# A decoder block on one core: roots by Newton steps on VectorE, SiLU at the projections' copies, the key-value product one round behind the context

### Which function is being tuned?

```python
def _layernorm(x, axis=-1, eps=1e-05):
    return (x - mean(x)) / sqrt(var(x) + eps)

def mixer(x, ...):
    zxbcdt = x @ W_in
    z, xs, Bm, Cm = ...                       # widths 256, 256, 64, 64
    dt = softplus(zxbcdt[..., 640:] + dt_bias)
    decay = exp(-exp(A_log) * dt)
    angle = dt[..., None] * inv_freq          # rotates pairs of the state
    # h = decay * rotate(h, angle) + dt * B x ;  y = C h   (scan over tokens)
    y = ys + D_skip * xs
    y = y * silu(z)
    y = y * rsqrt(mean(y * y) + 1e-05) * norm_weight
    return y @ W_out

def xattn(q, ctx, ...):
    kp = ctx @ Wk + bk                        # 128 -> 8
    vp = ctx @ Wv + bv                        # 128 -> 8
    # 16 heads of queries against the one kp, vp

x = x + mixer(_layernorm(x))
x = x + xattn(_layernorm(x), ctx_1024)
x = x + ffn(_layernorm(x))
```

### Which lines change?

In the first block, `keep_projected` applies SiLU while it copies z out of PSUM, with the table loaded ahead of the projections; the three `gate_tokens` pieces go. The key-value product of context s - 1 is made in round s, behind the transposes of context s; each later step of that chain moves a round too, so there are B + 3 rounds. The angle arithmetic is split over rounds 3 to 8, and the sines run in round 8. In the mixer the three `roots` calls on ScalarE with their table loads go; VectorE makes 1/sqrt by a shifted-integer first guess and three Newton steps, each step waiting for the one before: in round 2 for the first block of rows, in round 5 and before round 7 for four mean squares and four variances together. GpSimd reads the roots from the new tile `NV`.

```diff
@@ first block
                 def keep_projected(b, c):
-                    nc.scalar.copy(Z[:, n, :], bank(ZX[c])[:, 0:DI])
+                    nc.scalar.activation(Z[:, n, :], bank(ZX[c])[:, 0:DI], ACT.Silu)
                     nc.scalar.copy(XS[:, n, :], bank(ZX[c])[:, DI:2 * DI]).then_inc(z_saved[c], 1)
-                def gate_tokens(k):
...
+                warm(ACT.Silu)
                 keep_xnT(0)
...
-                for s in range(B + 2):
+                for s in range(B + 3):
                     if s < B:
                         keep_ctxT(s, 1)
                         keep_ctxT(s, 3)
-                        keep_kv(s)
-                    if s >= 2:
-                        keep_stack(s - 2)
+                    if 1 <= s <= B:
+                        keep_kv(s - 1)
+                    if s >= 3:
+                        keep_stack(s - 3)
...
-                    if s == 3:
+                    if s == 4:
                         carry_decays()
-                    if s == 6:
+                    if s == B:
                         angles()
-                        warm(ACT.Silu)
-                    if s > 6:
-                        gate_tokens(s - 7)
                 warm(ACT.Exp)
@@ VectorE
-                    if 1 <= s <= B:
-                        read_keys(s - 1)
+                    if 2 <= s <= B + 1:
+                        read_keys(s - 2)
...
                     if s == 3:
                         keep_sums()
-                    if s == 4:
-                        reduce_angles()
-                    if s == 5:
-                        bound_angles()
-                    if s == 6:
-                        scale_wout()
-                    if s >= 2:
-                        keep_stack(s - 2)
+                        spread_angles()
+                    if 4 <= s <= B:
+                        reduce_angles(s - 4)
+                    if s >= 3:
+                        keep_stack(s - 3)
+                scale_wout()
@@ TensorE
-                for s in range(B + 2):
+                for s in range(B + 3):
                     if s < B:
                         for q in range(4):
                             turn_ctx(s, q)
                     if 1 <= s <= B:
-                        turn_kv(s - 1)
-                    if s < B:
-                        make_kv(s)
-                    if s == 2:
+                        make_kv(s - 1)
+                    if s == 3:
                         sum_decays()
-                    if s >= 2:
-                        turn_stack(s - 2)
+                    if 2 <= s <= B + 1:
+                        turn_kv(s - 2)
+                    if s >= 3:
+                        turn_stack(s - 3)
@@ mixer, GpSimd
                 def scale_block(r):
-                    pool.wait_ge(rms_made, r + 1)
+                    pool.wait_ge(roots_made, r + 1)
...
                 def normalise_block(r):
-                    pool.wait_ge(var_made, r + 1)
+                    pool.wait_ge(roots_made, r + 2)
@@ mixer, ScalarE
-                def roots(b):
-                    warm(ACT.Sqrt)
-                    if b in VARIANCES:
...
-                    nc.scalar.activation(rs[:, 2, 4 * r:4 * r + 4], rs[:, 1, 4 * r:4 * r + 4], ACT.Sqrt).then_inc(rms_made, 1)
...
-                    if b in SCALES:
-                        roots(b)
-                        if b < B - 2:
-                            warm(ACT.Exp)
                 second_part(0)
                 save_yt(B - 2)
                 save_state(B - 1)
+                warm(ACT.Sqrt)
                 square_y(B - 1)
@@ mixer, VectorE
+                def roots(k, n):
+                    val, inv, err = (NV[:, k, i, 0:n] for i in range(3))
+                    v(nc.vector.tensor_scalar(inv.bitcast(i32), val.bitcast(i32), 1, None, ALU.logical_shift_right))
+                    v(nc.vector.tensor_scalar(inv.bitcast(i32), inv.bitcast(i32), -1.0, RSQRT_SEED, ALU.mult, ALU.add))
+                    for step in range(3):
+                        v(nc.vector.scalar_tensor_tensor(err, inv, -0.5, val, ALU.mult, ALU.mult))
+                        v(nc.vector.tensor_tensor(err, err, inv, ALU.mult))
+                        v(nc.vector.scalar_tensor_tensor(inv, err, 1.5, inv, ALU.add, ALU.mult))
+                    dve.sem_inc(roots_made, 1)
...
-                    if b in SCALES:
-                        mean_square(SCALES[b])
+                    if b in (2, 5):
+                        mean_square(b // 3)
+                        roots(b // 3, 4 if b == 2 else 8)
                     gate_y(b)
-                    if b in VARIANCES:
-                        variances(VARIANCES[b])
+                    if b in (4, 6):
+                        variances(b // 2 - 2)
...
                 for b in range(1, B - 1):
                     body(b, b % 2)
+                mean_square(2)
+                roots(2, 8)
                 body(B - 1, 1, last=True)
```

More of the change, by code:

```diff
@@ L113 @@
 NORM_STEPS = 3
-GATE_AT = (0, 4, 10, 16)
 QUARTERS = 4
-VAR_AT, TURN_UNIT, VAR_DONE = 12, 57, 3 + 2 * 3
+VAR_AT, TURN_UNIT = 12, 57
 MID_E, MID_U, MID_DT, MID_CUM, K_STEPS = 2, 3, 11, 15, 3
@@ L222, in build @@
         warmth = sb("warmth", [P, 24])
+        NV = sb("NV", [P, 3, 3, 8])
         SCR = sb("SCR", [P, SCRATCH])
@@ L388, in build @@
             mid_vec, mid_act, cum_made = S_("mid_vec"), S_("mid_act"), S_("cum_made")
-            trig_arg, z_gated = S_("trig_arg"), S_("z_gated")
+            trig_arg = S_("trig_arg")
             XN, ZX, BCB, CTXB, KV, STACK = 0, (1, 2), (3, 7), (4, 5, 6, 4), (1, 2), (0, 3)
@@ L648, in keep_sums, with spread_angles, reduce_angles @@
                     assert m.k == MID_CUM
-                def reduce_angles():
+                def spread_angles():
                     m(nc.vector.tensor_tensor(ANG, bc(CUM[:, 0, :, :], 3, PAIRS), fr, ALU.mult))
[L652 to L660, removed]
+                def reduce_angles(k):
+                    if k == 0:
+                        m(nc.vector.tensor_scalar(TR, ANG, float(0.5 / np.pi), ROUND, ALU.mult, ALU.add))
+                        m(nc.vector.tensor_scalar(TR, TR, ROUND, None, ALU.subtract))
+                    if k == 1:
+                        m(nc.vector.scalar_tensor_tensor(T2, TR, -TWO_PI_HI, ANG, ALU.mult, ALU.add))
+                    if k == 2:
+                        m(nc.vector.scalar_tensor_tensor(T2, TR, -TWO_PI_LO, T2, ALU.mult, ALU.add))
+                    if k == 3:
+                        nc.vector.tensor_scalar(T2, T2, PI, -PI, ALU.min, ALU.max).then_inc(trig_arg, 1)
+                    if k == 4:
+                        dve.wait_ge(trig_arg, 1)
+                        nc.vector.scalar_tensor_tensor(TR, T2, -1.0, T2, ALU.mult, ALU.min).then_inc(trig_arg, 1)
                 def scale_wout():
@@ L795, in build @@
             q_in_dram = [S_(f"q_in_dram{r}") for r in range(4)]
-            SCALES = {2: 0, 4: 1, 6: 2}
-            VARIANCES = {4: 0, 6: 1}
+            roots_made = S_("roots_made")
             def rows_of(r):
@@ L878, in scale_block @@
                 def scale_block(r):
-                    pool.wait_ge(rms_made, r + 1)
+                    pool.wait_ge(roots_made, r + 1)
                     pool.wait_ge(raw_saved, PRIME + 2 * r + 2)
                     for t in rows_of(r):
-                        nc.gpsimd.tensor_scalar(XC[:, t, :], XC[:, t, :], rs[:, 2, t:t + 1], None, ALU.mult).then_inc(scale_steps, 1)
+                        nc.gpsimd.tensor_scalar(XC[:, t, :], XC[:, t, :], NV[:, r, 1, t % 4:t % 4 + 1], None, ALU.mult).then_inc(scale_steps, 1)
                     pool.wait_ge(scale_steps, 4 * r + 4)
@@ L887, in normalise_block @@
                 def normalise_block(r):
-                    pool.wait_ge(var_made, r + 1)
+                    pool.wait_ge(roots_made, r + 2)
                     pool.wait_ge(scaled, r + 1)
                     for t in rows_of(r):
-                        last = nc.gpsimd.tensor_scalar(XC[:, t, :], X[:, t, :], MV[:, t, 0:1], st[:, 2, t:t + 1], ALU.subtract, ALU.mult)
+                        last = nc.gpsimd.tensor_scalar(XC[:, t, :], X[:, t, :], MV[:, t, 0:1], NV[:, r + 1, 1, 4 + t % 4:5 + t % 4],
+                                                       ALU.subtract, ALU.mult)
                     last.then_inc(normed, 1)
@@ L1064, in keep_raw @@
                     nc.vector.tensor_copy(XC[:, n, :], bank(SEG)[:, 0:L].rearrange("p (c d) -> p c d", c=CH)).then_inc(raw_saved, 1)
-                v = Steps(dve, var_steps)
+                v = Steps(dve, S_("root_steps"))
                 def mean_square(r):
-                    n = slice(4 * r, 4 * r + 4)
                     dve.wait_ge(raw_saved, PRIME + 2 * r + 2)
-                    v(nc.vector.tensor_scalar(rs[:, 1, n], rs[:, 0, n], 1.0 / DI, EPS, ALU.mult, ALU.add))
-                    nc.vector.reciprocal(rs[:, 1, n], rs[:, 1, n]).then_inc(rms_ready, 1)
```

(17 more changed lines are left out.)

### Where does the old version spend its time?

One profiled execution on the slowest core, in us unless ns is written; L12 is line 12 of the kernel. 1 busy time (PEld: TensorE's weight loads), 2 busy tenths in 40 slices (PEclk: granted clock), 3 DMA queues, 4 the chain that ended last, 5 costly groups with the idle time before them and its releaser, 6 DMA issues.

```text
span 842.6 us, 15953 instructions
## 1 busy us (share of the span) xinstructions
PE 776.3 (92%) x5892; PEld 318.1 (38%) x5892; DVE 691.4 (82%) x1374; ACT 567.1 (67%) x1136; POOL 151.7 (18%) x296
## 2 busy tenths in 40 slices
PE   3886598877989999999999999999999999999997
PEld 2554376651223333333333333333333333333545
DVE  5366598748989999999999999999999999654663
ACT  2655445542258888888888888888888888876130
POOL 2044588649210000000000000000000000000000
PEclk9999799975579999999999999999999999999999
DMA  6143000011100000000000000000000000000000
GB/s 183 50 146 87 1 2 2 1 41 34 40 10 16 1 19 2 15 19 1 17 18 1 17 16 4 15 7 13 15 2 18 16 2 2 3 1 1 14 12 26
DMA packets 19916, 18.70 MB, mean 22 GB/s; under 512 B 6904, under 2 KB 16128, under 8 KB 19840
## 3 DMA queue, kind: packets, MB, share of 16 engines
q1 hardware_dynamic: 19840, 17.70, 7.3%
HBM read 14.46 MB, written 2.62 MB: 20 GB/s over the span
## 4 chain that ended last, share of the span: by engine, by line
PE 73%; DVE 2%; SPq 1%; DMA 0%; ACT 0%; issue 0%; POOL 0%; DVEq 0%
PE PS L1903 24%; PE PS L1894 15%; PE PS L1883 14%; PE PS L1855 9%; PE PS L1993 2%; PE PS L1971 2%; PE PS L1973 2%; PE PS L1914 1%; DVE XS L1542 1%; SPq L1340 1%; PE PS L1843 1%; PE PS L1859 1%; PE PS L1983 1%; PE PS L1932 0%; PE PS L1950 0%; DVE st L1527 0%
## 5 line engine op out<-in xcount | busy, mean ns | idle before, releaser
L1542 DVE TENSOR_REDUCE XS<-PS 128x1 f32<-128x512 f32 (+1 forms) x832 | 499.1, 662 | 27.9 <-PE PS L1855 25.9
L1472 ACT ACTIVATE Z<-PS 128x512 f32<-128x512 f32 x832 | 429.6, 602 | 84.2 <-PE PS L1894 81.8
L1855 PE MATMUL PS<-KSall,SCR 64*128 64x512 bf16 x768 | 263.1, 401 | 5.6 <-DVE XS L1542 5.6
L1894 PE MATMUL PS<-SCR,XS 64*128 64x512 bf16 x832 | 230.4, 378 | 2.9 <-DMA SCR<-XS 2.9
L1883 PE MATMUL PS<-SCR,KSall 64*128 64x512 bf16 x832 | 233.1, 381 | 0.0
L1903 PE MATMUL PS<-Z,Vall 128*32 128x512 f32 x1664 | 221.6, 605 | 0.6 <-ACT Z L1472 0.6
L1883 PEld LDWEIGHTS PS<-SCR,KSall 64*128 64x128 bf16 x832 | 58.3, 94 | 169.8 <-ACT Z L1472 142.6
L1855 PEld LDWEIGHTS PS<-KSall,SCR 64*128 64x128 bf16 x768 | 58.2, 94 | 91.7 <-DVE XS L1542 68.1
L1894 PEld LDWEIGHTS PS<-SCR,XS 64*128 64x128 bf16 x832 | 59.9, 95 | 49.0 <-DMA SCR<-XS 3.4
L1783 POOL TENSOR_TENSOR ONall<-XS 128x32 f32<-128x32 f32 x64 | 13.4, 241 | 331.9 <-PE PS L1894 284.4
L1903 PEld LDWEIGHTS PS<-Z,Vall 128*32 128x32 f32 x1664 | 32.7, 108 | 49.1 <-ACT Z L1472 38.8
(11 more groups left out here) (252 smaller groups left out, 790.5 us busy)
## 6 DMA issues: line engine op xcount, KB each, us to landing
SCR<-in_ctx SPq DMA_DIRECT2D x8, 768.0 KB
SCR<-q_parts SPq DMA_DIRECT2D x64, 48.0 KB
q_parts<-SCR SPq DMA_DIRECT2D x36, 32.0 KB
X<-in_x SPq DMA_DIRECT2D x2, 512.0 KB, 4.9
SCR<-q_parts SPq DMA_DIRECT2D x32, 32.0 KB
out<-X SPq DMA_DIRECT2D x4, 256.0 KB, 2.3
SCR<-q_parts SPq DMA_DIRECT2D x32, 16.0 KB
SCR<-XS SPq DMA_DIRECT2D x32, 6.0 KB
```

The costliest lines, as they stand in the source:

```text
L1472: nc.scalar.activation(PB[(p * KT + kt) % PBUFS][:, j, :], bank(fill_bank(n)), ACT.Exp).then_inc(fill_taken, 1)
L1542: nc.vector.tensor_reduce(out, of, axis=AX.X, op=ALU.max, negate=True).then_inc(unit_taken, 1)
L1855: last = nc.tensor.matmul(bank(slot), Q[:, qt * P:(qt + 1) * P], K[:, s * 512:(s + 1) * 512], start=True, stop=True)
L1894: nc.tensor.matmul(bank(fill_bank(n)), KSR[p // 2 % 2][rows, kt * P:(kt + 1) * P], QR[p % QBUFS][rows, j // 2 * 512:(j // 2 + 1) * 512], s ...
```

### How long did it take before?

| what | value |
|---|---|
| median of 3 runs | 852.53 us (851.29 to 853.36) |
| profiled execution, its own time | 844.45 us |
| its span in the profile | 842.6 us |
| TensorE busy in the span | 776.3 us (92%) |
| VectorE busy | 691.4 us (82%) |
| ScalarE busy | 567.1 us (67%) |
| GpSimd busy | 151.7 us (18%) |
| ScalarE table loads | 16, 20.5 us |
| from the first context transpose to the end of the first block (34.44 to 90.84) | 56.40 us, TensorE busy 36.81, VectorE 33.11, ScalarE 35.07 |
| mixer block (90.84 to 186.68) | 95.84 us, TensorE busy 78.41, VectorE 72.79, ScalarE 47.22, GpSimd 71.17 |

### Did it help?

Slower: a run takes 0.73% more time than it did.

| | before | after |
|---|---|---|
| median of 14 runs | 848.69 us (846.8 to 853.36) | 855.97 us (850.77 to 859.46) |
| ratio after to before | | 1.0073, 95% interval 1.0054 to 1.0092 |
| profiled execution, its own time | 844.45 us | 854.7 us |
| its span | 842.6 us | 852.9 us |

The account below looks back on a forecast made before the run. No engine was taken as full: hand-overs bound the keys-and-values stage, and VectorE sets the mixer's pace. Gains of 6 + 1 + 2 = 9 us from 852.5 us gave 843.5 us, with 835.0 to 850.5 us holding it 8 times in 10.

Parts of the forecast that it names:

- The context rounds and the end of the first block gain 7 us: Keys-and-values stage: 6 us of 19 us slack given back by the one-round lag, 1 us more at the end.
- The slack: Keys-and-values stage: 19 us; eight TensorE rounds of 4.31 us need about 34.5 us, yet 53.4 us pass.
- SiLU at the copies costs nothing: First block: the new SiLU at the copies is free, since ScalarE idles there between copies.
- The mixer's rounds win 5.4 us of VectorE's waits as the table loads go: Mixer: six table loads leave ScalarE; about 1.8 us of VectorE waiting goes in each of three rounds, 5.4 us.
- Three chains of 2.5 to 3.5 us, two of them in waits that are there anyway: Mixer, VectorE: three chains of eleven dependent steps at 0.2 to 0.3 us; two lie in rounds where VectorE waits anyway.
- Net gain of 2 us in the mixer: Mixer: 5.4 us of waits won, set against the three chains on VectorE, leaves 2 us.
- Attention does not change: Attention: no change in time.
- Slower only if every step cost 0.70 us with nothing hidden: Mixer: 33 root steps cost 23 us, no gain from the lag, about 868 us; slower by over 0.2% given 0.07.
- The rival: Strongest way to end slower: every VectorE root step costs 0.70 us unhidden, about 868 us; any slowdown over 0.2% given 0.07.

### Why was the prediction wrong?

It forecast 843.5 us, 9 us less than the 852.5 us known then; the kernel took 855.97 us against 848.69 us, 0.73% more (0.54 to 0.92%). The three runs known then were themselves 3.8 us above the median of 14.

The main cause is the place of one result. The roots of the variances of the first block of rows were made on VectorE in round 5, together with the next mean squares, and no longer straight behind the variances at the end of round 4. GpSimd's list has the normalising of those rows ahead of its rotation for the last round, so GpSimd stood 8.04 us, TensorE waited 1.12 us for the normalised rows and 4.27 us for the rotated C, and VectorE 6.61 us for the outputs. Moving the same steps one round earlier, with nothing else altered, brought the kernel from 1.0073 to 0.9976 of the time before, about 8 us. The other way round, with the new first block, the roots on ScalarE and the second pair a round late, the kernel took 1.0126 of the time before against 0.9956 with the pair in its place.

That 0.9956, the new first block with the roots left on ScalarE, also says what the new mixer cost: 1.17%, about 10 us, as it was built, and 0.20%, about 1.7 us and less than the intervals can tell from nothing, with the roots made a round earlier.

Point by point:

- *The context rounds and the end of the first block gain 7 us.* Right in direction, and too large by the traces. With only the first block changed the kernel took 845.8 us, a ratio of 0.9956, 3.7 us; on top of the changed mixer the same edit brought 0.87%, about 7.4 us, against only four runs of the kernel without it; in the trace the stage shrank by 4.8 us. The slack was reckoned from a round of 4.31 us. The best round after took 4.95 us, as the last transpose of a context waits for VectorE's copy of the first bank, behind pieces of soft-plus and angle arithmetic (0.75 to 2.02 us in each of the last five rounds of transposes); one round waited 2.69 us for the context's transfer; and the last three stacks each waited for GpSimd's splitting, 1.04, 1.76 and 1.47 us.
- *SiLU at the copies costs nothing.* Right: 0.38 us an instruction where the copy took 0.37 us, and its table load at the start stands in a wait.
- *The mixer's rounds win 5.4 us of VectorE's waits as the table loads go.* Half seen. The waits for the projection behind rounds 2 and 4 went (2.52 and 2.19 us before, under 0.1 us after); that behind round 6 did not (3.70 and 3.86 us). In round 2 the steps on VectorE took more than the wait had: the round grew from 11.69 to 13.67 us. Round 4, which lost two table loads and got no root in return, went from 12.86 to 10.04 us, and round 5, which got that root, from 10.31 to 12.28 us. The six table loads that were to leave ScalarE are a miscount: five left the mixer and one came, so the kernel went from 16 to 12 in all.
- *Three chains of 2.5 to 3.5 us, two of them in waits that are there anyway.* The sizes were fair: 3.95 us from 119.75 in round 2, with steps up to 0.97 us, and 2.2 us each for the other two, at 0.20 us a step. (Eleven steps at the estimated 0.2 to 0.3 us make 2.2 to 3.3 us.) Whether two of them hide is open. With the roots a round earlier, 18 steps fewer gave 0.54%, some 4.6 us give or take 3 us, which speaks against it; with the roots as first placed they gave 0.15%, nothing clear of noise.
- *Net gain of 2 us in the mixer.* This is the step that failed. It added and took away time on VectorE only, and never asked who waits for the root and what stands behind that wait: GpSimd, 8.04 us, with the last round's C behind it. The mixer block went from 95.84 to 106.86 us.
- *Attention does not change.* Its work did not, but its start took 2.8 us more in the profiled execution. One VectorE instruction of four elements a lane took 5.73 us there and 2.89 us in the kernel before. Other kernels show either value (2.90 us with the mixer alone changed and with the roots made a round earlier, 5.75 us with the first block alone changed), so it is not tied to the roots. What decides it, and how often each value comes in unprofiled runs, stays open.
- *Slower only if every step cost 0.70 us with nothing hidden.* The rival had the wrong mechanism. The slower end came through order, with steps that mostly cost 0.20 us.

The lower clock made the lateness dearer. From its first transpose of that C to the last outputs of round 6 TensorE took 2.8 us before (164.94 to 167.72, granted clock 1.00) and 5.2 us after (166.76 to 172.00, granted clock 0.50), in both without a wait between; the granted clock of the whole mixer was 0.89 before and 0.82 after.

### What carries over to other kernels?

When work moves from one engine to another, ask first when its consumer now gets the result and what stands behind that wait in the consumer's own list; a small result made a round late cost about 8 us here, and the 33 steps on VectorE with the result in time no more than could be told from noise (0.9976 of the time before, where roots left on ScalarE gave 0.9956). Batching two small results to save a chain delays the earlier one by the distance between them (7 us here, variances at 146.5 us and root at 153.4 us): make each straight behind its inputs if an in-order list waits for it, or put that list's urgent work in front. A best round read from a trace is not the round that a rearrangement will reach: 4.31 us was read before, and 4.95 us was the best after.

### What did the runs show of the hardware?

A dependent VectorE instruction of four or eight elements a lane took 0.17 us and followed the last at 0.20 us, but up to 0.97 us in round 2, when GpSimd worked beside it; in the two chains at 0.20 us a step GpSimd stood idle. Eight elements cost the same as four: the last steps of round 2's chain, on four elements and with GpSimd idle, took 0.16 us.

VectorE's instruction of four elements that writes the variance plus epsilon in attention took 5.73 us after, while GpSimd's memsets ran; at its first call, at 195.19 us, the same line took 0.17 us. VectorE's timeline after:

```profile
205.52 5.73 DVE L1517 TENSOR_SCALAR st<-MV 128x4 f32<-128x4 f32 x1
```

GpSimd's timeline after:

```profile
205.64 2.73 POOL L1801 MEMSET SCR<- 128x1024 bf16 x3
...
209.74 1.49 POOL L1803 MEMSET XS<- 128x1664 bf16 x1
```

It ended with the third group of memsets, at 211.2 us. In the kernel before it ended with the first, at 201.8 us; VectorE's timeline there, then GpSimd's:

```profile
198.93 2.89 DVE L1527 TENSOR_SCALAR st<-MV 128x4 f32<-128x4 f32 x1
```

```profile
199.06 2.73 POOL L1811 MEMSET SCR<- 128x1024 bf16 x3
```

The Trainium skill, "SBUF — State Buffer", section "Who interferes with whom", says that VectorE and GpSimd share one pair of ports as an exclusive lock and that `tensor_scalar` is among the operations that can take it, in its two-port modes. The ends of the two instructions agree with such a lock; no run here isolates it.

A ScalarE table load took 1.28 us, and the next function started at once behind it (load at 127.54, function at 128.84). ScalarE's timeline before:

```profile
127.54 1.28 ACT L351 ACT_TABLE_LOAD   x1
128.84 0.20 ACT L351 ACTIVATE warmth<-eps 128x1 f32<-128x1 f32 x1
```

The Trainium skill, "ScalarE: Activation LUTs", section "What ACT_TABLE_LOAD costs", gives about 1283 ns for the load, which the trace agrees with, and about 1380 ns more for a drain, which these rows do not show: from the end of the instruction before the load (127.53) to the start of the next function pass 1.31 us, and the measurement decides here.

TensorE's clock was at its lower level, 1.2 GHz, for all of the start of attention in both kernels (granted clock 0.50), with the engine busy for 82% of it before and 78% after. The main scores began at 238.30 us before and 247.70 us after; the granted clock read 0.78 from 240 to 245 us before and 0.67 from 250 to 255 us after, and 1.00, the full 2.4 GHz, from 245 and 255 us on. It had fallen in the mixer's last rounds, behind a wait of TensorE for ScalarE's copy (2.49 us before, 2.16 us after): 0.57 from 176.67 to 182 us before, and 0.50 from 182 to 187 us after.
